# Search stage of a transformer block: output projection with its bias row, next queries and next scores ahead of the experts; second routing half in the pipeline

### Which function is being tuned?

```python
# four blocks of attention and feed-forward on x (8 batches of 128 tokens, width 128); all fp32
x = x + _L1_xattn_ref(_layernorm(x), ctx, ctx, ...)      # "attn1"
x = x + _L1_ffn_ref(_layernorm(x), ...)                  # "moe1": 8 experts, top 2 of a softmax, capacity, gelu
x = x + _L2_xattn_ref(_layernorm(x), ctx, ...)           # "attn2": top-32 attention
x = x + _L2_ffn_ref(_layernorm(x), ...)                  # "ecr2", "ec2": expert choice
...
# _L2_xattn_ref, 16 heads of 8
Q = split(x @ Wq.T + bq); K = split(ctx @ Wk.T + bk); V = split(ctx @ Wv.T + bv)
scores = einsum('bhsd,bhnd->bhsn', Q, K) / sqrt(8)
topk_scores, topk_indices = top_k(scores, 32)
context = softmax(topk_scores) @ V[topk_indices]
return context @ Wo.T + bo
```

### Which lines change?

The order of work in the search stage is changed on all engines, and some operations with it.

- Output projection: it comes right behind the first expert matmuls of the last slot, and no longer at the slot's end. Its bias row is a second matmul with one row into the same bank, so that VectorE's separate bias add goes.
- Scores of the next batch's first slot: ahead of the slot's experts on TensorE and ScalarE. The queries are announced and split in two pieces, the first group of heads alone and then the other three.
- The first batch's queries come one slot earlier, between the experts.
- Routing of the second half: its transposes, logits and counts come later, between the experts of steps -1 and 0, in another bank; its exponents stand beside the first search exponents on ScalarE; VectorE's part is cut in two and stands in the search loop.
- The values of attn2 are projected, and their bias added, in the tail of attn1 and not between the experts.
- `split_keys` uses two GpSimd operations on all rows in place of three.

```diff
-TOPK = {**{k: n for k, n in ATTN.items() if k not in ("sx", "p")}, "ss": NG, "topk": NG, "sd": NG, "sk": NG, "ex": NG, "psel": NG}
+TOPK = {**{k: n for k, n in ATTN.items() if k not in ("sx", "p")}, "qb": 2, "q_up": 2, "qst": 2, "ss": NG, "topk": NG, "sd": NG, "sk": NG, "ex": NG, "psel": NG}
...
+        R_BANKS = A_BANK, W2_BANK
...
+            step(pool.memset(low_rows[:, :], 0.0))
+            for part in range(1, NPART, 2):
+                step(pool.memset(low_rows[GW * part:GW * (part + 1), :], 1.0))
...
                 part = k_part[:, :, bass.ds(b * P, P)]
                 hold(pool, k_evac, b + (B * i + 1))
-                pool.tensor_tensor(part, k_raw[:, p, :, :], one[:, :].unsqueeze(2).to_broadcast([P, NG, P]), ALU.mult)\
+                pool.tensor_tensor(part, k_raw[:, p, :, :], low_rows[:, :].unsqueeze(2).to_broadcast([P, NG, P]), ALU.mult)\
                     .then_inc(k_upper, 1)
 
-                pool.wait_ge(k_upper, b + (B * (i - 1) + 1))
-                rows = slice(GW, 2 * GW)
-                pool.tensor_tensor(part[rows], k_raw[rows, p, :, :], part[rows], ALU.subtract).then_inc(k_lower, 1)
-                pool.wait_ge(k_lower, b + (B * (i - 1) + 1))
-                rows = slice(3 * GW, 4 * GW)
-                pool.tensor_tensor(part[rows], k_raw[rows, p, :, :], part[rows], ALU.subtract).then_inc(k_split, 1)
+                hold(pool, k_upper, b + (B * (i - 1) + 1))
+                pool.tensor_tensor(part, k_raw[:, p, :, :], part, ALU.subtract).then_inc(k_split, 1)
                 pool.wait_ge(k_split, b + (B * (i - 1) + 1))
...
             def experts_and_attention(mo, at):
 
+                def split_pieces(b, p):
+
+                    if b >= 2:
+                        pool.wait_ge(s["s_ps"], of(at, "s_ps", b - 1, 0))
+                    for n, cols in ((1, slice(0, P)), (2, slice(P, 4 * P))):
+                        pool.wait_ge(s["qb"], of(at, "qb", b, n))
+                        pool.tensor_tensor(q_st[:, p, cols], qb[:, cols], one[:, :].to_broadcast([P, cols.stop - cols.start]),
+                                           ALU.mult).then_inc(s["q_up"], 1)
+                        pool.wait_ge(s["q_up"], of(at, "q_up", b, n))
+                        pool.tensor_tensor(q_st[P // 2:P, p, cols], qb[P // 2:P, cols], q_st[P // 2:P, p, cols],
+                                           ALU.subtract).then_inc(s["qst"], 1)
+                        pool.wait_ge(s["qst"], of(at, "qst", b, n))
...
-                        if g == 2 and has(1):
+                        if g == 2 and has(1) and b >= 0:
                             scale_of(at, b + 1, 1 - p)
                         if g == 3 and has(1):
-                            split(at, b + 1, 1 - p)
+                            split_pieces(b + 1, 1 - p)
                             if b < 0:
                                 pool.wait_ge(v_ready, 4)
                             bring_values(at, b + 1, 1 - p)
...
                             pool.tensor_tensor(xb_of(b + 2), xb_of(b + 2), bias_row[:, :], ALU.add).then_inc(s["xm"], 1)
+                        if (b, g) == (-1, 1):
+                            scale_of(at, 0, 0)
...
@@ -778,22 +793,22 @@
             def route_turn(half):
                 pe.wait_ge(m_xn_ready, HB * (half + 1))
                 if half:
-                    pe.wait_ge(m_gates_ready, half)
+                    pe.wait_ge(v_ready, 4)
                 for j in range(HB):
-                    ins = pe.transpose(A_BANK[:, P * j:P * (j + 1)], m_xn[:, HB * half + j, :], ident[:, :])
+                    ins = pe.transpose(R_BANKS[half][:, P * j:P * (j + 1)], m_xn[:, HB * half + j, :], ident[:, :])
                 ins.then_inc(m_xnT_ps, 1)
 
...
                 pe.wait_ge(m_xnT_ready, half + 1)
                 for j in range(HB):
-                    ins = pe.matmul(A_BANK[:, E * j:E * (j + 1)], m_xnT[:, HB * half + j, :], wr[:, 0, :],
...
+                count = R_BANKS[half][:, 64:64 + HB * E].rearrange("p (b e) -> p b e", e=E)
...
@@ -901,6 +916,8 @@
                                 pe.wait_ge(ld_small, SMALL)
                                 route_turn(0)
                             if (b, g) == (B, 3):
+                                pe.wait_ge(s["sx"], of(ph, "sx", B - 1, NG))
+                                project_values(2, bank[0:2])
                                 route_logits(0)
...
                 def scores(b, p, g):
-                    if g == 0:
-                        pe.wait_ge(s["qst"], of(at, "qst", b))
+                    if g < 2:
+                        pe.wait_ge(s["qst"], of(at, "qst", b, g + 1))
...
                     ins.then_inc(s["y_ps"], 1)
 
+                def turn_input(b, p):
+                    pe.wait_ge(s["xn"], of(at, "xn", b))
+                    pe.wait_ge(s["qb"], of(at, "qb", b, 0))
+                    pe.transpose(A_BANK[:, 0:P], xn[:, p, :], ident[:, :]).then_inc(s["xnT_ps"], 1)
+
+                def project_queries(b, p):
+                    pe.wait_ge(s["xnT"], of(at, "xnT", b))
+                    for i in range(NG):
+                        ins = pe.matmul(A_BANK[:, P * i:P * (i + 1)],
+                                        wq_rep[:, layer, i, :, :].rearrange("p a f -> p (a f)"),
+                                        xnT[:, p, :], start=True, stop=True)
+                    ins.then_inc(s["q_ps"], 1)
+
...
                 def step(b, p, has):
-                    if isinstance(b, int) and b == -1:
-                        project_values(2, (bank[4], bank[1]))
...
-                        if g == 3 and has(1):
-                            pe.wait_ge(s["xn"], of(at, "xn", b + 1))
-                            if b < 0:
-                                pe.wait_ge(m_gates_ready, 2)
-                            pe.wait_ge(s["qb"], of(at, "qb", b + 1, 0))
-                            pe.transpose(A_BANK[:, 0:P], xn[:, 1 - p, :], ident[:, :]).then_inc(s["xnT_ps"], 1)
+                        if g == 3 and has(1) and b >= 0:
+                            turn_input(b + 1, 1 - p)
...
                             products(b2, p if k2 == 0 else 1 - p, g2)
-                        if g == 3 and has(1):
...
+                        if g == 3 and has(1) and b >= 0:
+                            project_queries(b + 1, 1 - p)
                         if g == 2 and has(-1):
+                            if b == 1:
+                                pe.wait_ge(m_gates_ready, 2)
                             pe.wait_ge(s["oT"], of(at, "oT", b - 1))
-                            if not (isinstance(b, int) and b == 1):
...
                         if has(kp):
                             inner(bp, 2 * pair)
+                        if g == 3 and has(-1):
+                            pe.wait_ge(s["onT"], of(at, "onT", b - 1))
+                            pe.matmul(W2_BANK[:, 0:D], onT[:, 1 - p, :], wo_T[:, layer, :], start=True, stop=False)
+                            pe.matmul(W2_BANK[:, 0:D], one[0:1, :].to_broadcast([1, P]), bo_row[0:1, layer, :], start=False,
+                                      stop=True).then_inc(s["o_ps"], 1)
+                        if g == 3 and has(1):
+                            if b == -1:
+
+                                pe.wait_ge(v_ready, 4)
+                                pe.wait_ge(k_placed, 16 * PLACES * 2 * layer + 1)
+                            scores(b + 1, 1 - p, 0)
                         if has(kq):
                             outer(bq, 2 * last + 1)
+                        if (b, g) == (-1, 2):
+                            turn_input(0, 0)
                         if has(kp):
                             inner(bp, 2 * pair + 1)
+                        if (b, g) == (-1, 2):
+                            project_queries(0, 0)
+                        if has(kp):
                             outer(bp, 2 * pair)
-                        if (b, g) == (-2, 2):
+                        if (b, g) == (-1, 1):
                             route_turn(1)
-                        if (b, g) == (-2, 3):
+                        if (b, g) == (-1, 2):
                             route_logits(1)
-                        if (b, g) == (-1, 1):
+                        if (b, g) == (0, 0):
                             route_count(1)
...
-                        if isinstance(b, int) and b == -1 and g == NG - 1:
-
-                            pe.wait_ge(v_ready, 4)
-                            pe.wait_ge(k_placed, 16 * PLACES * 2 * layer + 1)
-
-                        if g == NG - 1 and has(1):
-                            scores(b + 1, 1 - p, 0)
...
-                        if g == 3 and has(-1):
-                            pe.wait_ge(s["onT"], of(at, "onT", b - 1))
-                            pe.matmul(W2_BANK[:, 0:D], onT[:, 1 - p, :], wo_T[:, layer, :], start=True,
-                                      stop=True).then_inc(s["o_ps"], 1)
...
+                def copy_input(b, p):
```

(84 more changed lines are left out.)

### Where does the old version spend its time?

How to read it: one execution, slowest core, us unless ns; L and a number is a source line. 1 busy time by engine, 2 the same in 40 slices (tenths; PEclk the granted TensorE clock), 3 DMA queues, 4 the chain that set the end, 5 groups by cost and what they waited for, 6 DMA issues and landing times.

```text
span 870.4 us, 17565 instructions
## 1 busy us (share of the span) xinstructions
PE 658.6 (76%) x5173; PEld 553.5 (64%) x5176; DVE 612.9 (70%) x2618; ACT 555.1 (64%) x1242; POOL 376.2 (43%) x417
## 2 busy tenths in 40 slices
PE   5378865569979867767786843374999689999998
PEld 5355533446659856656775732163888466899998
DVE  2988899747872499998898899858704678434332
ACT  2757745668864678777777743122345978778775
POOL 5524235647752376675666755518502332000000
PEclk9679975569998989988888875565899999999999
DMA  5260000000022000000000020000014000000000
GB/s 131 16 194 1 2 0 1 0 1 1 1 49 49 2 1 2 2 2 1 2 1 2 2 81 17 0 1 0 1 34 162 0 2 1 2 8 3 6 3 7
DMA packets 33031, 17.15 MB, mean 20 GB/s; under 512 B 11781, under 2 KB 29757, under 8 KB 32957
## 3 DMA queue, kind: packets, MB, share of 16 engines
q1 hardware_dynamic: 32957, 16.26, 7.3%
HBM read 13.63 MB, written 0.52 MB: 16 GB/s over the span
## 4 chain that ended last, share of the span: by engine, by line
PE 40%; DVE 28%; ACT 13%; issue 9%; POOL 7%; SPq 1%; DMA 0%; DVEq 0%; ACTq 0%; POOLq 0%
DVE sb_shared L2013 7%; PE bank L1110 7%; PE bank L1118 7%; DVE sb_v L2004 5%; PE bank L977 4%; POOL sb_q_st L568 2%; PE bank L948 2%; PE bank L1195 2%; ACT sb_k_st L1323 2%; ACT L1468 2%; POOL sb_q_st L565 2%; PE bank L839 2%; DVE sb_k_st L2256 2%; PE bank L850 1%; PE bank L759 1%
## 5 line engine op out<-in xcount | busy, mean ns | idle before, releaser
L2013 DVE MATCH_REPLACE8 sb_shared<-sb_v,sb_shared 128x128 f32<-128x128 f32 x512 | 135.4, 276 | 0.0
L2004 DVE MAX8 sb_v<-sb_shared 128x8 f32<-128x128 f32 x512 | 110.5, 278 | 10.5 <-ACT sb_shared L1476 8.0
L540 POOL TENSOR_TENSOR sb_rstd<-sb_ve,sb_minus_half 128x1 f32<-128x1 f32 x48 | 26.5, 552 | 192.1 <-DVE sb_ve L1705 178.1
L977 PE MATMUL bank<-sb_w,sb_hT 128*128 128x128 f32 x512 | 77.5, 300 | 42.2 <-ACT sb_id_rep L1485 42.2
L977 PEld LDWEIGHTS bank<-sb_w,sb_hT 128*128 128x128 f32 x512 | 69.7, 211 | 45.9 <-ACT sb_hT L1468 45.7
L1571 ACT ACTIVATE sb_k_part<-bank,sb_b_col 128x128 f32<-128x128 f32 x256 | 70.8, 386 | 26.2 <-PE bank L1110 26.0
L1872 DVE TENSOR_REDUCE sb_mx<-bank 128x4 f32<-128x512 f32 x96 | 65.5, 682 | 14.2 <-PE bank L759 13.6
L948 PE MATMUL bank<-sb_ctx_tok,sb_w 128*128 128x128 f32 x512 | 74.2, 292 | 0.9 <-DVE sb_x_res L1917 0.9
L2107 DVE SCALAR_TENSOR_TENSOR sb_x_res<-bank,sb_gates,sb_x_res 128x128 f32 (+1 forms) x64 | 22.4, 351 | 69.7 <-PE bank L1118 69.7
L565 POOL TENSOR_TENSOR sb_q_st<-sb_qb,sb_one 128x512 fp32r<-128x512 f32 x32 | 33.3, 1042 | 86.6 <-ACT sb_qb L1365 46.7
L948 PEld LDWEIGHTS bank<-sb_ctx_tok,sb_w 128*128 128x128 f32 x512 | 67.7, 206 | 3.8 <-issue 3.7
(11 more groups left out here) (300 smaller groups left out, 1640.5 us busy)
## 6 DMA issues: line engine op xcount, KB each, us to landing
sb_w<-in_L_ffn_w SPq DMA_DIRECT2D x16, 256.0 KB, 5.1
sb_w<-in_L_ffn_W SPq DMA_DIRECT2D x16, 256.0 KB, 4.5
sb_k_st<-sb_k_part SPq DMA_DIRECT2D x32, 64.0 KB
sb_w<-in_L_ffn_W_down SPq DMA_DIRECT2D x2, 456.0 KB
sb_w<-in_L_ffn_W_up SPq DMA_DIRECT2D x1, 682.0 KB
sb_ctx_tok<-in_ctx SPq DMA_DIRECT2D x1, 512.0 KB, 4.1
sb_x_res<-in_x SPq DMA_DIRECT2D x1, 512.0 KB, 5.3
out<-sb_x_res SPq DMA_DIRECT2D x8, 64.0 KB, 1.6
```

Of the source, the lines that this page charges most:

```text
L977: ins = pe.matmul(Y_BANK[1][:, 0:D], hT[:, e % 2, c, :], w2[:, e, c, :], start=(c == 0), stop=(c == NC - 1))
L2004: found[j] = own.mark(dve.max(v8[:, r, j, rnd, :], src[:, r, j, :]))
L2013: taken[j] = own.mark(dve.match_replace(sel[:, r, j, :], v8[:, r, j, rnd, :], src[:, r, j, :], TAKEN))
```

### What were the times without the change?

| | |
|---|---|
| time, median of 3 runs | 873.47 us (872.5 to 874.5) |
| profiled execution: its own time, span | 872.2 us, 870.4 us |
| busy PE (TensorE matmul), DVE (VectorE), ACT (ScalarE), POOL (GpSimd) | 658.6, 612.9, 555.1, 376.2 us |
| MATCH_REPLACE8 and MAX8 of the search, busy | 135.4 and 110.5 us |
| mean granted clock of TensorE | 0.853 of full speed |

### Faster or slower?

The edit saved 2.5% of the run time.

The changed kernel takes 851.7 us (median of 4 runs, 850.91 to 854.05) against 873.99 us for the kernel before beside it: a ratio of 0.9753, 95% interval 0.9729 to 0.9778. That is 22.3 us faster, half as much again as the 14.7 us that were forecast, and 0.7 us above the lower end of the predicted range of 851 to 868 us. The profiled execution has a span of 849.2 us, 21.2 us less than before.

The account below looks back on a forecast made before the run. VectorE's top-32 search was taken as the pacemaker. Gains of 7 us from waits, 2.4 us from the bias add and 5.3 us at the start (net of 2.5 us) sum to 14.7 us: about 859 us, between 851 and 868.

Parts of the forecast that it names:

- count 7 of 10.5 us of waits, since part will come back as a wait for scores: In VectorE's search, waits of 10.5 us for the output projection shrink by 7 us; TensorE and ScalarE are nearly as busy.
- the bias add is worth 8 x 0.30 = 2.4 us: At the end of each of eight search batches, taking the bias add off VectorE saves 0.30 us, 2.4 us in all.
- the start gives 1.9 + 2.6 + 1.5 + 1.8 us: Before the first search: value projection moved 1.9, table loads gone 2.6, query split in pieces 1.5, earlier queries 1.8 us.
- 2.5 us for the values in attn1's tail: In the tail of the attention before the search, the moved value projection and its bias adds cost 2.5 us.
- fewer split operations on GpSimd count as nothing: On GpSimd, having fewer split operations was counted as no gain.

### Why was the prediction right in direction and range, and short in size?

The forecast was 859 us from 873.47, a gain of 14.7 us; the kernel took 851.7 us against 873.99, a gain of 22.3 us. The main cause of the outcome is that VectorE's search no longer stops. Before, VectorE waited 2.3 to 2.6 us at the end of each of batches 2 to 5 for the output projection; after, a batch takes 31.24 us in place of 34.12 (batches 3 to 5), and 12.3 of the 21.2 us of the profiled spans lie between the ends of batches 1 and 6. With the old order of the last slot put back in the changed kernel it took 867.3 us, 15.6 us more, and waits of 3.0 us a batch were back.

**Where the forecast fell short.** By VectorE's timelines the search, from its first MAX8 to its last add, is 12.1 us shorter (273.3 to 261.2), where 9.4 were forecast: 7 for the waits and 2.4 for the bias add. The stretch from attn1's first residual add to the first search is 5.0 us shorter, where 5.3 were forecast. The stages ahead of attn1, for which nothing was counted, hand over 4.8 us earlier. So in this pair of traces the larger part of what was missing lies ahead of attn1, and the smaller, 2.7 us, in the search. The range held by 0.7 us, which is partly luck: the forecast had no term for the clock, and none for what came ahead of attn1.

**The clock, which the forecast left out.** In each of batches 3 to 5 of the old order TensorE idled twice for long: 1.95 to 1.98 us in the second slot, where ScalarE had waited 0.6 us for GpSimd's product of what VectorE found, and 2.65 us in the last slot, while ScalarE worked without a gap through the query biases, two function-table loads of 1.28 us and an expert's activation. Behind these idle times the granted clock was 0.50, which is 1.2 GHz, and the way from the last idle time to the projection took 3.06 us in batch 2 where it took 1.65 in batch 1 at full clock, 1.4 us more; VectorE waited 2.3 us there. That the clock carries most of the wait was shown by adding work: with eight unused matmuls (1.79 us) a slot in the kernel before, its order unchanged, no idle time of TensorE between 320 and 480 us passed 1.02 us, the clock stayed at 1.00, the wait fell to 0.4 us a batch, and the kernel took 865.0 us, 8.4 us less than before. The new order does without added work: the projection and the next scores stand in the time in which TensorE waited for ScalarE, and no idle time reaches 1.4 us. The Trainium skill, page "TensorE: Matmul & The Clock Gate", section "HAM oscillation — how this bites in real kernels", describes a loop in which a wait in each pass lets the clock fall and the next pass starts slow. The trace agrees: the clock fell behind the idle times of each pass (0.83 on average from 390 to 450 us before, 1.00 after). Whether VectorE's wait brings on the next fall, so that the waits feed themselves, is not shown: the fall in the second slot of batch 2 came before VectorE's first wait for the projection, and with the unused matmuls ScalarE's wait in the second slot was still there (0.81 us) while the clock stayed up.

**Step "count 7 of 10.5 us of waits, since part will come back as a wait for scores": wrong.** All of it went, and the wait for scores in the search is 0.2 us. The step read TensorE's 22.5 and ScalarE's 24.2 busy us of 30 as little room. Part of TensorE's time was matmuls at half clock: a batch kept it busy for 26.1 us before (batch 4) and for 23.3 us after (batch 3), and with the new order VectorE's own 31.24 us set the pace of a batch. Both moves count: with the projection alone put back the kernel took 860.3 us and VectorE waited 1.3 to 2.0 us a batch; with the next scores alone put back it took 856.9 us and waited only in the first two batches.

**Step "the bias add is worth 8 x 0.30 = 2.4 us": too small.** The add was two operations, and the second, which read two tiles from on-chip memory, was slow where it came near the start of a GpSimd operation. From VectorE's and GpSimd's timelines of the kernel before, at the ends of batches 1 and 2:

```profile
360.60 0.86 DVE L1742 TENSOR_TENSOR sb_x_res<-sb_x_res,sb_t_row 128x128 f32<-128x128 f32 x1
...
394.56 0.29 DVE L1733 TENSOR_TENSOR sb_t_row<-bank,sb_bo_row 128x128 f32<-128x128 f32 x1 [2.29 <-PE bank L1045]
394.89 0.39 DVE L1742 TENSOR_TENSOR sb_x_res<-sb_x_res,sb_t_row 128x128 f32<-128x128 f32 x1
```

```profile
360.26 1.05 POOL L594 TENSOR_TENSOR sb_p_sb<-sb_shared,sb_v 128x512 f32<-128x512 f32 x1 [0.20 <-DVEq L2018]
...
394.08 1.05 POOL L594 TENSOR_TENSOR sb_p_sb<-sb_shared,sb_v 128x512 f32<-128x512 f32 x1
```

and from VectorE's after, where the add reads the matmul's bank and one tile:

```profile
382.22 0.29 DVE L1780 TENSOR_TENSOR sb_x_res<-bank,sb_x_res 128x128 f32<-128x128 f32 x1
```

The old add ends at 361.46 us, 0.15 us behind GpSimd's operation, which ends at 361.31; at 394.89 it came late in that operation and took 0.39 us, and again it ends 0.15 us behind it. Seven of the eight adds meet that operation, and all seven end 0.15 or 0.16 us behind it. With the unused matmuls on TensorE, where VectorE waited little, the add took 0.89 or 0.90 us in five batches in a row. The eight adds sum to 4.1 us before and 2.3 us after, so the bias row on TensorE gave 2.4 + 1.8 = 4.2 us of VectorE's time. It pays only with the waits gone: with the old order put back and the bias row kept on TensorE a batch took 34.1 us, as before. The Trainium skill, page "SBUF — State Buffer", section "SBUF: two separate sides", says that a VectorE operation with two inputs from that memory and a GpSimd operation that reads it take one pair of ports in turn and that the loser waits for the whole instruction; the trace agrees, with adds that end just behind GpSimd's operation, up to 0.90 us against 0.29.

**Step "the start gives 1.9 + 2.6 + 1.5 + 1.8 us" (value projection moved away, function-table loads off the path, queries split in pieces, queries earlier): right in sum.** That is 7.8 us; between attn1's last add and the first search 8.5 us went. Of the single terms the split's is seen in the chain (2.32 to 0.83 us, 1.5 less); the 1.8 us for the earlier queries no run shows. With the second routing half alone put back that stretch was 3.5 us longer, though the whole kernel took only 1.5 us more (853.2 us), as the search then carried 1.3 us less of routing.

**Step "2.5 us for the values in attn1's tail": right, 2.6 us.** The last step of attn1, from the seventh residual add to the eighth, grew from 4.4 to 7.0 us, and it is 7.0 us too with the key split in three operations. The other 0.9 us that attn1 lost lie elsewhere: two of its adds, which also read two on-chip tiles, took 1.40 and 1.27 us in place of 0.28, both ending 0.15 us behind GpSimd's second split operation; with the split in three operations they took 0.28 us again.

**Step "fewer split operations on GpSimd count as nothing": wrong by a little.** The stages ahead of attn1 hand over 4.8 us earlier in this pair of traces; over eight profiles the split is worth about 2.6 us of it, and the rest moves from profile to profile. With three operations put back the kernel took 853.2 us, 1.5 us more and not clear of the runs' spread.

What is open: how much of the 15.6 us with the old order is clock and how much order was not run inside the changed kernel; the value projection, the earlier queries and the split in pieces were not put back one by one; and a few us move from profile to profile in stages that none of this touches.

### What carries over to other kernels?

When TensorE waits for an engine that is nearly as busy, look at the granted clock of short stretches, at the idle time ahead of each fall, and at the same matmul's time on both sides of it: part of its busy time at a low clock is only slowness (26.1 us a batch here, 23.3 at full clock), and there is more room than it shows. Put work that has to be done anyway into the engine's idle time: here the projection and the next scores went there, and the longest idle time in batches 2 to 5 fell from 2.65 to 1.38 us. Before an add of two on-chip tiles is charged at its shortest time, look at what GpSimd does at that moment: the same add took 0.35 to 0.90 us beside one GpSimd operation.

### What did the runs show that was not expected?

Work added to TensorE made a kernel faster: 48.8 busy us of matmuls whose results nobody reads, in the kernel before, and 8.4 us less in all. Idle times of 1.96 us on TensorE were followed by a lower clock in some batches (0.89 from 390 to 420 us with the projection put back) and not in others (1.00 from 360 to 390 us, with an idle time of the same length), and 2.76 us in batch 0 of the kernel before left it at 1.00.
